# Attention and mixture-of-experts block on one core: 64-row products in one stretch a pair, maxima turned by VectorE and four DMAs

## The chip, the core and the metric

The kernel runs on one core of a Trainium2 chip. A core has TensorE (matrix products, written to PSUM), VectorE, ScalarE and GpSimd (elementwise work), SyncE (SP), which only issues DMAs here, and 16 DMA engines. The engines run their own instruction streams in order and meet at semaphores. The time is device microseconds of one execution, lower is better.

## What is computed

Eight sequences of 256 tokens with 128 features pass one block: cross-attention with 16 heads of 64 and 128 extra memory keys, then a routed feed-forward part (8 experts of 176, 2 chosen, and a shared one of 352). All is float32.

```python
k_ext = concat([k_proj, mk]); v_ext = concat([v_proj, mv])      # 256 + 128 keys
scores = einsum('bhsd,bhtd->bhst', q, k) / sqrt(64)
attn = softmax(scores, axis=-1)
out = einsum('bhst,bhtd->bhsd', attn, v) @ wo_w + wo_b
x = x + tanh(g_xattn) * out                                     # q comes from layernorm(x)
combine = top-2 of softmax(x @ gate_w.T), scaled                # x = layernorm(x) here
g = silu(einsum('td,edf->etf', x, w_gate)) * einsum('td,edf->etf', x, w_up)
y = einsum('te,etd->td', combine, einsum('etf,efd->etd', g, w_down)) + swiglu(x, shared)
x = x + tanh(g_ffn) * y
```

## The kernel before

Attention works in 32 pairs of heads (PAIRS, counted by gp): four blocks of 512 tokens (two sequences each) times eight pairs. A feed-forward part of 56 chunks (4 blocks of 14) follows. Float32 accuracy comes from splitting: an operand is a high part in a rounded format and a low part, and a product is three (high by high, high by low, low by high).

Each engine's order of work is written out by a table: `turns` gives every task a time in units of a pair, sorts by it, and the engine executes the list. Task letters on TensorE for pair gp:
- Q, K (L546) project queries and keys of a pair, three 512-column products each; ScalarE writes the high part (L838, L842), VectorE the low part (L1029, L1034).
- V (L559) projects values, six products of 256 columns; VectorE adds the bias and writes v_sb (L1047).
- M (L574), four a pair: plain scores of 128 queries against 384 keys for both heads, from the high parts only. VectorE takes their maximum (L1056).
- N (L585) turns the four columns of maxima into rows by four products with the identity; ScalarE copies them into `shift` (L848).
- S (L600, L604, L614), three a pair: scores with keys on the partitions. S0 is for the memory keys (L604, six products), S1 and S2 for the token keys (L614, twelve each). Each begins with two products of `top_row` and `shift` (L600) that subtract the maxima. ScalarE takes the exponential into `probs` (L862).
- A (L630, L637) weighs the values with the probabilities into `bank_o`; ScalarE copies it out (L869, task T).
- P (L651), every second pair: sums of the probabilities, which GpSimd has added over the three key blocks (L1331, L1335). VectorE inverts them (L1067, task R), SP spreads them by DMA to r_bc (L452, task B), GpSimd multiplies (L1341, C), then splits o (L1345, B).
- O (L663) projects four pairs, Z, L and G turn a block back, turn its layer norm and give the router's logits; c and x turn context and x of a coming block. All of these stand between Q and K of some pair.

Q, K, V and O use all 128 rows of the array. M and S use 64 rows (the head's width), two heads side by side, and A 128 rows by 64 columns, P 32 columns. M, S, Q, K and V share six PSUM banks in three doubles: S uses doubles 0, 1, 0, M uses 2, 0, 2, 1, and Q, K and V the halves of double 2. `take_double` and `take_single` wait until the reader of what stood in the bank before is done. `probs` has two buffers of a pair each (PSLOT), `o_raw` six (OSLOT).

The feed-forward chunks follow at F0 + FT * chunk: gate and up products (L700), SiLU on ScalarE (L929), product and weight on VectorE (L1187, L1193), high and low part (L937, L1380), down products (L724). The last pairs' normalising, projections and routing are spread between them (the LATE tables). Their weights come in by SP's DMAs (load_down, the gate and up loads) in the attention part.

## Time and profile before

| | before |
|---|---|
| median of 3 runs | 507.63 us (507.61 to 512.73) |
| profiled execution | 509.5 us, its span 507.6 us |
| TensorE products busy | 491.7 us, 97% |
| weight loads busy | 352.9 us, 70% |
| VectorE, ScalarE, GpSimd busy | 349.8, 289.2, 355.6 us |
| chain that ended last | TensorE 80%, VectorE 7%, DMA 4% |

Busy time says how long an engine's instructions ran, with the ends of products modelled. The timeline gives starts, and from one start to the next is what a step took. "Idle before" is the gap ahead of an instruction on its engine and what ended it; "issue" means that nothing in the profile accounts for it. Line numbers are those of the kernel before.

### The profile page before, as it was taken

The numbers are of one execution on the slowest core, as the hardware profiler recorded it, in microseconds if no ns is written. First come the engines' busy times: TensorE is split into PE (matmuls) and PEld (weight loads), VectorE is DVE, ScalarE is ACT, GpSimd is POOL, SyncE is SP. The second block draws the span as 40 slices with busy tenths as digits, with TensorE's granted clock in tenths as the row PEclk, the third lists the DMA queues.
The fourth block names the chain that finished last, engine by engine and source line by source line (L and its number), as shares of the span: only waits on it lengthen the run. The fifth ranks groups of instructions, "written<-read, shape, count | busy, mean of one in ns | idle before, by whom it ended". The sixth has DMA issues, their size and how long they took to land.

```text
span 507.6 us, 9325 instructions
## 1 busy us (share of the span) xinstructions
PE 491.7 (97%) x3463; PEld 352.9 (70%) x3467; DVE 349.8 (69%) x628; ACT 289.2 (57%) x429; POOL 355.6 (70%) x280
## 2 busy tenths in 40 slices
PE   7899999999999999999999999999999999998997
PEld 5666766667676666767666676767667777787885
DVE  3665668557566765766785577777989769668762
ACT  3454556554673655566465655655676674465553
POOL 3263657794498579749866993984999786865663
PEclk9899999999999999999999999999999999999999
DMA  8600000500320150041007303203700610000000
GB/s 289 174 0 2 2 1 9 77 0 1 52 34 2 13 71 1 1 58 28 1 3 133 93 1 47 37 3 49 113 1 1 77 29 0 1 21 1 1 23 21
DMA packets 19517, 18.66 MB, mean 37 GB/s; under 512 B 3224, under 2 KB 14608, under 8 KB 19472
## 3 DMA queue, kind: packets, MB, share of 16 engines
q1 hardware_dynamic: 18272, 15.95, 18.3%
q10 hardware_dynamic: 1200, 2.12, 1.3%
q8 instruction: 28, 0.46, 0.4%
q14 instruction: 17, 0.14, 0.1%
HBM read 8.62 MB, written 1.05 MB: 19 GB/s over the span
## 4 chain that ended last, share of the span: by engine, by line
PE 80%; DVE 7%; DMA 4%; issue 3%; ACT 3%; POOL 1%; SPq 0%; DVEq 0%; ACTq 0%; POOLq 0%
PE double L700 11%; PE bank_o L637 10%; PE double L546 8%; PE double L614 8%; PE double L574 7%; PE bank_o L630 6%; PE double L559 5%; PE bank_o L724 5%; PE double L600 5%; PE double L604 4%; PE bank_o L663 3%; PE bank_s L651 3%; DMA probs<-in_L_xattn_mk 2%; PE double L585 2%; DMA r_bc<-recip 2%
## 5 line engine op out<-in xcount | busy, mean ns | idle before, releaser
L1056 DVE TENSOR_REDUCE nmax<-double 128x2 fp32r<-128x768 f32 x128 | 116.5, 952 | 60.4 <-PE double L574 60.4
L862 ACT ACTIVATE probs<-double 128x1024 f32<-128x1024 f32 x96 | 95.9, 1025 | 41.8 <-PE double L614 31.9
L1331 POOL TENSOR_TENSOR psum_keys<-probs 128x1024 f32<-128x1024 f32 x32 | 76.3, 2385 | 34.1 <-PE bank_s L651 17.3
L1335 POOL TENSOR_TENSOR psum_keys<-psum_keys,probs 128x1024 f32<-128x1024 f32 x32 | 76.8, 2401 | 21.3 <-ACT probs L862 18.2
L1380 POOL TENSOR_TENSOR qk<-ffn_work,qk 128x512 fp32r<-128x512 f32 x42 | 54.5, 1301 | 25.2 <-ACT qk L937 25.0
L1341 POOL TENSOR_TENSOR o_raw<-o_raw,r_bc 128x512 f32<-128x512 f32 x32 | 41.8, 1315 | 34.5 <-DMA r_bc<-recip 34.4
L637 PE MATMUL bank_o<-probs,v_sb 128*64 128x256 f32 x512 | 60.9, 379 | 0.0
L637 PEld LDWEIGHTS bank_o<-probs,v_sb 128*64 128x64 f32 x512 | 36.7, 137 | 32.1 <-issue 14.0
L869 ACT ACTIVATE o_raw<-bank_o 128x512 f32<-128x512 f32 x32 | 19.1, 598 | 69.1 <-PE bank_o L637 66.6
L614 PEld LDWEIGHTS double<-qk 64*128 64x128 f32 x768 | 54.6, 185 | 4.2
L614 PE MATMUL double<-qk 64*128 64x256 f32 x768 | 56.0, 277 | 0.0
L700 PE MATMUL double<-xT,wqk 128*128 128x512 f32 x192 | 54.1, 398 | 0.5 <-DVE v_sb L1187 0.3
L929 ACT ACTIVATE ffn_work<-double 128x512 f32<-128x512 f32 x56 | 33.2, 594 | 31.0 <-PE double L700 30.7
L574 PE MATMUL double<-qk 64*128 64x384 f32 x256 | 42.3, 389 | 5.1 <-DVE qk L1034 2.8
L1029 DVE SCALAR_TENSOR_TENSOR qk<-double,bq,qk 128x512 fp32r<-128x512 f32 x32 | 24.0, 751 | 33.7 <-ACT qk L838 33.7
L724 PE MATMUL bank_o<-qk,wvs 128*128 128x512 f32 x112 | 43.8, 397 | 0.0
L574 PEld LDWEIGHTS double<-qk 64*128 64x128 f32 x256 | 21.0, 184 | 31.4 <-issue 25.5
L600 PE MATMUL double<-shift,top_row 64*128 64x512 f32 x192 | 41.5, 428 | 1.0 <-issue 0.7
L700 PEld LDWEIGHTS double<-xT,wqk 128*128 128x128 f32 x192 | 35.6, 188 | 9.4 <-DVE v_sb L1187 1.2
L1345 POOL TENSOR_TENSOR oT<-o_raw,oT 128x512 fp32r<-128x512 f32 x32 | 41.4, 1306 | 0.0
L700 PE MATMUL double<-xT,cT 128*128 128x512 f32 x144 | 41.0, 393 | 0.0
L1187 DVE TENSOR_TENSOR ffn_work<-double,ffn_work 128x512 f32<-128x512 f32 x42 | 28.7, 686 | 17.2 <-PE double L700 11.7
(174 smaller groups left out, 895.3 us busy)
## 6 DMA issues: line engine op xcount, KB each, us to landing
r_bc<-recip SPq DMA_DIRECT2D x64, 128.0 KB, 3.8
x_tok<-in_x SPq DMA_DIRECT2D x4, 256.0 KB, 5.4
ffn_work<-in_ctx SPq DMA_DIRECT2D x4, 256.0 KB, 8.4
out<-ffn_work SPq DMA_DIRECT2D x3, 256.0 KB, 2.3
ffn_work<-in_L_ffn_w_gate SPq DMA_DIRECT2D x1, 704.0 KB, 6.0
ffn_work<-in_L_ffn_w_up SPq DMA_DIRECT2D x1, 704.0 KB, 6.6
bv_room<-in_L_ffn_w_down SPq DMA_DIRECT2D x8, 88.0 KB, 3.6
probs<-in_L_xattn_wq_w ACTq DMA_DIRECT2D x1, 512.0 KB, 4.0
```

Of the source, the lines that this page charges most:

```text
L574: ins = nc.tensor.matmul(bank[:, hh, 0:T], q_of(gp, 0)[rows, c * P:(c + 1) * P], k_high(gp)[rows, at:at + T], start=True, stop=True)
L600: nc.tensor.matmul(bank[:, hh, :], top_row[heads[hh], :], shift[heads[hh], gp % 2, :], start=True, stop=False)
L614: ins = nc.tensor.matmul(bank[:, hh, cols], keys[rows, :], q_of(gp, qs)[rows, cols], start=False, stop=(bb == BB - 1 and k == 2))
L637: ins = nc.tensor.matmul(bank_o[hh * DK:(hh + 1) * DK, cols], v_sb[:, g % 2, 2 * bb + j - 1, at:at + DK], probs[:, slot, j, hh, cols], sta ...
L700: ins = nc.tensor.matmul(bank, gate_up(w, ws, chunk(n)), xT[:, xs, block(n // NJ)], start=(k == 0), stop=(k == 2))
L724: ins = nc.tensor.matmul(bank_d[:, :], wd_parts[wpart][:, chunk(n), :], hid_parts[:, n % RING, hs, :], start=(n % NJ == 0 and k == 0), sto ...
L862: nc.scalar.activation(probs[:, gp % PSLOT, j, :, :], double_of("S", n)[:, :, :], ACT.Exp).then_inc(att["exped"], 1)
L1056: nc.vector.tensor_reduce(nmax[:, gp % 2, c:c + DK + 1:DK], double_of("M", n)[:, :, 0:T], axis=AX.X, op=ALU.max, negate=True).then_inc(att ...
L1331: nc.gpsimd.tensor_tensor(total, at[:, 0], at[:, 1], ALU.add).then_inc(att["summed1"], 1)
L1335: nc.gpsimd.tensor_tensor(total, total, at[:, 2], ALU.add).then_inc(att["summed"], 1)
L1341: nc.gpsimd.tensor_tensor(o, o, r_bc[:, gp % RSLOT, :], ALU.mult).then_inc(att["normed"], 1)
L1380: nc.gpsimd.tensor_tensor(hid_parts[:, n % RING, 1, :], hid[n % RING], hid_parts[:, n % RING, 0, :].bitcast(F32), ALU.subtract).then_inc(f ...
```

## The change

It does the following, all at once.
- M and S of one stretch stand together: pair gp's S0, S1, S2 and pair gp+1's four M. Weighing of pair gp follows in the same period, then K and Q (in this order), V, and the next stretch. Before, M was in two places, and weighing belonged to the pair before.
- M uses doubles 1, 1, 1, 2, S doubles 0, 2, 0, K and Q the two halves of double 2, V `bank_o`, and c, x, Z, L, G, O a half of double 1.
- N and ScalarE's copy are gone. VectorE keeps the eight columns of maxima in PSUM (double 1, behind the scores), casts them to bfloat16, subtracts to get the rest in bfloat16 too, and turns 32x32 blocks (`turn_maxima`). Four DMAs on SP (`rows_in`) put the rows into `shift`, four rows a head pair in place of one float32 row. `shift` and `top_row` are bfloat16. In S0 the products with `top_row` come after the memory scores instead of ahead.
- `probs` has one buffer; `o_raw` has eight slots, two of them in a new tile `spare`, which also takes what was loaded into the second buffer.
- SP's order is a table too. The last pair's `rows_in` stands ahead of broadcasts 28 to 31 and of the selector; load_down stands ahead of it.
- F0 moves from PAIRS + 0.2 to PAIRS - 0.82: the first gate and up products stand between the last maxima and the last S. They wait for three of the four weight pieces, and a later chunk for the fourth.

```diff
-PSLOT = 2
-OSLOT = 6
+OSLOT = 8
...
-F0 = PAIRS + 0.2
+F0 = PAIRS - 0.82
...
+           "K": [(1, -1.34)], "Q": [(1, -1.27)], "V": [(1, -1.13)],
+           "M": [(1, -1.0), (1, -0.8), (1, -0.69), (1, -0.67)],
+           "S": [(1, 0.02), (1, 0.11), (1, 0.22)], "A": [(1, 0.36), (1, 0.45), (1, 0.54)],
...
+SHORT = [n for n in range(2, PAIRS) if n % NPAIR in (2, 3, 4, 6, 7)]
+LAST_PE = {**{("M", CH * n): n - 0.95 for n in SHORT}, ("Z", NBLK - 2): PAIRS - 1.36, **{("A", 3 * PAIRS - 3 + j): PAIRS - 0.7 + 0.02 * j for j in range(3)}}
...
-        S_DOUBLE, M_DOUBLE = (0, 1, 0), (2, 0, 2, 1)
...
+        S_DOUBLE, M_DOUBLE = (0, 2, 0), (1, 1, 1, 2)
...
+                def rows_in(gp):
+
+                    after(sp, att["turned"], gp)
+
+                    after(sp, att["scored_t"], 3 * (gp - 2) + 2)
+                    for b in range(P // PART):
+                        row = shift[0:1, gp % 2, b * PART:(b + 1) * PART]
+                        dst = bass.AP(row.tensor, row.offset, [[PART * row.ap[0][0], 4], [P, CH], [1, PART]])
+                        sp.dma_start(dst, nmax_t[b * PART:b * PART + 4 * CH, :]).then_inc(row_in[gp % 2], 16)
...
                     if j == 0:
                         for k, (ks, qs) in enumerate(((0, 0), (0, 1), (1, 0))):
                             for hh, rows in enumerate(heads):
-                                ins = nc.tensor.matmul(bank[:, hh, :], mem_k[rows, p, ks, :], q_of(gp, qs)[rows, :],
-                                                       start=False, stop=(k == 2))
+                                nc.tensor.matmul(bank[:, hh, :], mem_k[rows, p, ks, :], q_of(gp, qs)[rows, :],
+                                                 start=(k == 0), stop=False)
+
+                        after(pe, row_in[gp % 2], gp // 2, 16 * P // PART)
...
+                def turn_maxima(gp):
+
+                    whole = nmax_of(gp).rearrange("p (h c) -> p h c", h=2)
+                    part = nmax_2[:, 0:4 * CH].rearrange("p (h k c) -> p h k c", h=2, k=2)
+                    after(dve, att["maxed"], CH * gp + CH - 1)
+                    after(dve, att["turned"], gp - 1)
+                    nc.vector.tensor_copy(part[:, :, 0, :], whole).then_inc(att["parted0"], 1)
+                    after(dve, att["parted0"], gp)
+                    nc.vector.tensor_tensor(part[:, :, 1, :], whole, part[:, :, 0, :], ALU.subtract).then_inc(att["parted1"], 1)
+                    after(dve, att["parted1"], gp)
+
+                    after(dve, row_in[(gp - 1) % 2], (gp - 1) // 2, 16 * P // PART)
+                    nc.vector.transpose(nmax_t[:, :], nmax_2[:, :]).then_inc(att["turned"], 1)
```

How the order changes on TensorE, in a pair of the last block. Before, from the values of one pair on (L559 V, L585 N, L546 Q and K with an output projection L663 between, L600, L604, L614 S, L574 M, L630 and L637 A):

```order
L559 MATMUL double<-wvs,cT 128x256 x6
L585 MATMUL double<-ident_r,nmax 65x128 x4
L546 MATMUL double<-xT,wqk 128x512 x3
L663 MATMUL bank_o<-oT,wo_sb 128x512 x12
L546 MATMUL double<-cT,wqk 128x512 x3
L600 MATMUL double<-shift,top_row 128x512 x2
L604 MATMUL double<-qk,mem_k 128x512 x6
L600 MATMUL double<-shift,top_row 128x512 x2
L614 MATMUL double<-qk 128x256 x12
L574 MATMUL double<-qk 128x384 x4
L630 MATMUL bank_o<-probs,mem_v 64x512 x2
L637 MATMUL bank_o<-probs,v_sb 64x256 x8
```

Behind these rows come four more M, S2 and the next V. After the change (L574 is K and Q there, L587 V, L626, L620 and L642 S, L604 M, L658 and L665 A):

```order
L574 MATMUL double<-cT,wqk 128x512 x3
L574 MATMUL double<-xT,wqk 128x512 x3
L587 MATMUL bank_o<-wvs,cT 128x256 x6
L626 MATMUL double<-qk,mem_k 128x512 x6
L620 MATMUL double<-shift,top_row 128x512 x2
L604 MATMUL double<-qk 128x384 x2
L620 MATMUL double<-shift,top_row 128x512 x2
L642 MATMUL double<-qk 128x256 x12
L604 MATMUL double<-qk 128x384 x2
L620 MATMUL double<-shift,top_row 128x512 x2
L642 MATMUL double<-qk 128x256 x12
L604 MATMUL double<-qk 128x384 x4
```

All 64-row products stand together now, weighing follows them, and the first L604 stands ahead of L626 in three pairs of eight.

On VectorE in the same part. Before (L1056 the maxima, L1047 V's copy, L1029 and L1034 the low parts of q and k; the rest is layer norm statistics):

```order
L1034 SCALAR_TENSOR_TENSOR qk<-double2,bk,qk 128x512
L1056 TENSOR_REDUCE nmax<-double2 128x2
L1056 TENSOR_REDUCE nmax<-double0 128x2
L1088 BN_STATS ln_stat<-x_tok 128x6 x4
L1056 TENSOR_REDUCE nmax<-double2 128x2
L1056 TENSOR_REDUCE nmax<-double1 128x2
L1047 TENSOR_TENSOR v_sb<-double2,bv_room 128x512
```

After (L1065 and L1060 the low parts of k and q, L1089 the maxima, L1078 V's copy, L1098 to L1104 the turn):

```order
L1065 SCALAR_TENSOR_TENSOR qk<-double2,bk,qk 128x512
L1060 SCALAR_TENSOR_TENSOR qk<-double2,bq8,qk 128x512
L1089 TENSOR_REDUCE double1<-double1 128x2
L1078 TENSOR_TENSOR v_sb<-bank_o,bv_room 128x512
L1089 TENSOR_REDUCE double1<-double1 128x2 x2
L1089 TENSOR_REDUCE double1<-double2 128x2
L1098 CAST nmax_2<-double1 128x2x4
L1100 TENSOR_TENSOR nmax_2<-double1,nmax_2 128x2x4
L1104 STREAM_TRANSPOSE nmax_t<-nmax_2 128x32
```

Both low parts and V's copy now stand in front of the maxima, and three small operations behind them. On SP each pair's four row DMAs (L479) are new, between the spreads of the reciprocals (L469):

```order
L479 DMA shift<-nmax_t 4x4x32 x28
L469 DMA r_bc<-recip 64x1x512 x8
L479 DMA shift<-nmax_t 4x4x32 x16
L469 DMA r_bc<-recip 64x1x512 x8
L479 DMA shift<-nmax_t 4x4x32 x16
```

Eight spreads (four pairs' worth) stand in a row, and the next pair's rows behind them.

## Rows read from the trace of the kernel before

**Rows 1.** The page: busy us, share of the span, instructions; TensorE's clock in tenths
```profile
PE 491.7 (97%) x3463; PEld 352.9 (70%) x3467; DVE 349.8 (69%) x628; ACT 289.2 (57%) x429; POOL 355.6 (70%) x280
...
PEclk9899999999999999999999999999999999999999
```

**Rows 2.** Line L585, all: duration ns min/median/max, first and last start us
```profile
L585 PE MATMUL double<-ident_r,nmax x128: 218/224/277, 23.0 to 363.9; 128*65 128x128 f32 x128
```

**Rows 3.** Timeline of TensorE's products, one pair: start us, us, line, tiles, count
```profile
227.62 0.46 PE L585 MATMUL double<-ident_r,nmax 128*65 128x128 f32 x4
227.92 0.90 PE L546 MATMUL double<-xT,wqk 128*128 128x512 f32 x3
228.66 0.95 PE L685 MATMUL bank_o<-gw,x2ln 128*128 128x8 f32 x8
229.46 0.94 PE L546 MATMUL double<-cT,wqk 128*128 128x512 f32 x3
230.34 0.50 PE L600 MATMUL double<-shift,top_row 64*128 64x512 f32 x2
230.68 0.86 PE L604 MATMUL double<-qk,mem_k 64*128 64x512 f32 x6
...
232.32 0.77 PE L574 MATMUL double<-qk 64*128 64x384 f32 x4
233.02 1.08 PE L630 MATMUL bank_o<-probs,mem_v 128*64 128x512 f32 x4
...
235.76 0.62 PE L574 MATMUL double<-qk 64*128 64x384 f32 x4
...
237.26 0.98 PE L559 MATMUL double<-wvs,cT 128*128 128x256 f32 x6
238.12 0.46 PE L585 MATMUL double<-ident_r,nmax 128*65 128x128 f32 x4
```

**Rows 4.** Timeline of TensorE's weight loads, same pair, idle time before in brackets
```profile
230.34 0.19 PEld L600 LDWEIGHTS double<-shift,top_row 64*128 64x128 f32 x2 [0.37 <-issue]
...
232.65 0.18 PEld L574 LDWEIGHTS double<-qk 64*128 64x128 f32 x2 [0.26 <-ACT probs L862]
```

**Rows 5.** Timeline of VectorE, same pair
```profile
229.58 0.75 DVE L1029 SCALAR_TENSOR_TENSOR qk<-double,bq,qk 128x512 fp32r<-128x512 f32 x1 [1.11 <-ACT qk L838]
...
230.46 0.19 DVE L1123 TENSOR_TENSOR route_work<-bank_o,route_work 128x32 f32<-128x32 f32 x1
...
232.70 1.82 DVE L1056 TENSOR_REDUCE nmax<-double 128x2 fp32r<-128x768 f32 x2 [0.79 <-PE double L574]
...
238.27 0.69 DVE L1047 TENSOR_TENSOR v_sb<-double,bv_room 128x512 f32<-128x512 f32 x1 [0.21 <-PE double L559]
```

**Rows 6.** Timeline of ScalarE, same pair
```profile
230.45 0.69 ACT L842 ACTIVATE qk<-double,bk 128x512 fp32r<-128x512 f32 x1 [0.38 <-PE double L546]
231.57 1.02 ACT L862 ACTIVATE probs<-double 128x1024 f32<-128x1024 f32 x1 [0.44 <-PE double L604]
```

**Rows 7.** Groups of instructions by form: busy us, mean ns, idle us before and releasers
```profile
L1335 POOL TENSOR_TENSOR psum_keys<-psum_keys,probs 128x1024 f32<-128x1024 f32 x32 | 76.8, 2401 | 21.3 <-ACT probs L862 18.2
L1331 POOL TENSOR_TENSOR psum_keys<-probs 128x1024 f32<-128x1024 f32 x32 | 76.3, 2385 | 34.1 <-PE bank_s L651 17.3 <-ACT probs L862 16.8
...
L651 PE MATMUL bank_s<-psum_keys,ones_half 128*32 128x512 f32 x128 | 17.0, 605 | 0.0
```

**Rows 8.** Tile r_bc: ns min/median/max of the issues, us to landing
```profile
L452 SPq DMA_DIRECT2D r_bc<-recip x64: 544/594/1336, 86.7 to 403.8; - x64
...
DMA to landing us min/median/max: 3.0/3.8/4.8
```

**Rows 9.** Tensor out: ns min/median/max of the issues, us to landing
```profile
L491 SPq DMA_DIRECT2D out<-ffn_work x5: 372/384/468, 416.0 to 505.2; - x5
...
DMA to landing us min/median/max: 1.9/2.3/2.3
```

**Rows 10.** Line L1208: ns min/median/max
```profile
L1208 DVE CAST v_sb<-comb x4: 782/954/1271, 366.8 to 464.9; 128x32 bf16<-128x32 f32 x4
```

## What the change was predicted to do

> **What bounds the kernel now.** Read the busy shares first: TensorE is busy 97% of the span at the full clock, every other engine about 57 to 70% [rows 1]. So the question for each edit is what it does to TensorE's own stream. Next the turning of the maxima: its 128 small products start between 23.0 and 363.9 us [rows 2], so the 31 periods between the first and the last pair take some 11.0 us each. The rest, some 144 us behind the last one, is the feed-forward part, whose products the diff leaves alone.
>
> Then the timeline of one pair [rows 3]. From the N of one pair (227.62) to the next (238.12) are 10.50 us. The router's eight products take 228.66 to 229.46 of it, so a bare pair is **9.70 us**. The reader is to see two things in it. First, what a product costs in a run of its kind: 0.23 us a 512-column one (0.12 for 256 columns, 0.17 for 384; two heads' 64-row products run side by side and count once). Second, what a change of tile shape costs. K needs 0.88 us (229.46 to 230.34) where 3 x 0.23 = 0.70 would do, and the first 64-row product behind it needs 0.34 for 0.23. The weight loads show why: between shapes they sit idle 0.37 us, put down to "issue", where inside a run they are ahead of the products [rows 4]. I price a change of shape at 0.2 us, 0.1 on either side. A third kind of loss is a real wait: the third score product waited for an exponential [rows 4], and M0+M1 took 0.70 for 2 x 0.17 plus 0.1 at the shape's end, so 0.26 is wait.
>
> **What is removed from a pair.** N goes: 0.30 us (227.62 to 227.92), and about 0.05 in V's end and 0.05 in Q's start, together 0.4. Of four changes of shape (QK to S, M to A, A to M, S to V) three are left (V to 64-row, to A, back to K): 0.2. The unchanged pieces keep their steps: weighing 2.74 with its shape's end (233.02 to 235.76), memory scores 0.70, a token stretch of S 0.95 with its maxima product (together 230.68 to 232.32). The bare pair without any wait is then 9.70 - 0.4 - 0.2 - 0.26 = 8.84; my schedule below, which adds the pieces up one by one, has 8.77. ScalarE's copy of the turned maxima goes too, but ScalarE has room [rows 1].
>
> **What the new order waits for.** Maxima are now taken inside the stretch. VectorE reads 0.21 us behind a product's end, ScalarE the same (K's columns end at 230.24, its copy starts at 230.45) [rows 5, 6]. I lay one pair out with t = 0 at the end of weighing:
> - Products: K 0.2 to 0.9, Q to 1.6, V to 2.31, the 64-row stretch from 2.51.
> - ScalarE writes q's high part 1.8 to 2.49 (0.69 each [rows 6]); VectorE q's low part 2.53 to 3.28, then V's copy 3.2 to 3.89, then maximum 0, 3.82 to 4.77 (0.75, 0.69 and 0.95, each next one 0.07 to 0.08 early, as 2 x 0.95 fit into 1.82 [rows 5]).
> - In 5 of 8 pairs (the table SHORT) the products are memory scores to 3.21, maxima product to 3.44, M0 to 3.61, S1 to 4.56. M1 goes to the same bank and waits for maximum 0: 4.77 + 0.15 = 4.92, to 5.09. S2 ends 6.04; M2 waits for maximum 1 (6.24), 6.39 to 6.56; M3 to 6.73; weighing 6.88 to 9.48. **Waits 0.7, pair 9.48.**
> - In the other 3 M0 comes first and V's copy second: maximum 0 is done by 4.15, and only S2 waits, 0.25, for the exponential of S0 (3.81 to 4.83, 1.02 us [rows 6]). **Pair 9.02.**
>
> Mean 9.31 against 9.70: 0.39 a pair, **12.1 us over 31 periods**. The sums (17.0 us in 16 groups, 1.06 us every second pair [rows 7]), the output projections and other turns stand in both kernels and cancel.
>
> **The new path of the maxima.** Behind M2 at 6.56: two maxima to 8.58, then cast, difference and 32x32 turn, 0.19 each and 0.04 for each wait, by a small operation that reads PSUM (L1123 [rows 5]): done at 9.27, 0.21 before the next t = 0. Then four DMAs on SP's queue. Issues take 0.37 to 0.60 us there, few more [rows 8, 9]; I take 0.45, so the last one is issued at 1.2. Their 16 short runs have no counterpart in the trace: the nearest are the output stores, 1.9 at least [rows 9], and the spreads of the reciprocals, 3.0 to 4.8, median 3.8 [rows 8]. I take 1.9, since those spreads move 128 KB each and this nearly nothing: landed at 3.1. It is needed at 3.21, plus 0.3 where four turns of a tile stand between K and Q (as N's four products took), and 1.1 later in the pairs with sums. So the even stretches (no sums) have 0.1 to 0.5 us of air, the odd ones over 1.1. Queued behind the waiting product are all three S, so nothing of the stretch could run ahead.
> "DMA: Bandwidth & Descriptors" of the Trainium skill, section on the anatomy of one DMA, gives about 2.0 us fixed for a DMA from GpSimd's queue; by that the landing would be 3.2, an estimate.
>
> SP's queue holds the spreads as well. The third and fourth of a group stand ahead of pair 4g+7's DMAs and wait for GpSimd's normalising; that pair's stretch has sums ahead, which covers up to 1.1. I allow **2 us in all** for late rows. probs is now one buffer: exponential 0 of a pair waits for the first sum of the pair before. GpSimd's two sums are 2.4 each [rows 7] from about 5.8 to 10.6, the next exponential 0 starts at 9.48 + 3.6 = 13.1, so GpSimd may be 4.8 late for the first sum before it costs. Moves of normalising by one slot stay inside that: nothing.
>
> **Ends.** At the start pair 0's maxima leave later by the turn and DMAs (0.7 + 3.4) instead of N and ScalarE's copy; V, the memory's turn and memory scores (about 3 us of products) fill it: 1 us lost. At the end the first two feed-forward products and the block's turn stand between the last maxima and the last S, about 2 us of cover on top of the sums and weighing; N is gone there too: 0.5 us won. load_down's ten DMAs go ahead of the last pair's four but are issued 4 to 5 us before (VectorE's v_ready against M3). Sum: -12.1 + 2 + 1 - 0.5 = **-9.6 us**. The profiled execution took 509.5 with a span of 507.6, the median of the runs is 507.63; the difference goes off the median: **498.0 us**.
>
> **Rivals.**
> - *Rows land late* (ends slower). If four DMAs behave like the spreads, 3.8, they are there at 1.2 + 3.8 + 0.15 = 5.15, 1.7 after the even stretches want them and 0.5 after the odd: 16 x 1.7 + 15 x 0.5 = 35 us, 531 in place of 498. It decides from a landing of about 2.7, where 16 stretches lose 0.6 each and the gain is gone. For it: r_bc's minimum is 3.0. Against: their own bytes are most of that. Chance 0.13.
> - *VectorE's turn waits for GpSimd.* Casts from SBUF of 32 elements took 782 to 1271 ns while GpSimd worked [rows 10]. If the turn (SBUF to SBUF) does so too, it is about 0.8 late, the even stretches lose 0.6: 16 x 0.6 = 10 us, **507**, no change. Against: the cast and the difference here read PSUM. Chance 0.12.
> "SBUF — State Buffer" of the Trainium skill, section on who interferes with whom, says that one-source VectorE operations in a two-port mode and GpSimd's exclude each other for a whole instruction, and names copy and cast, not a transpose; the long casts agree with it.
> - *VectorE is no limit* (waits vanish, as each maximum starts sooner than I think): 8.77 a pair, 0.93 x 31 = 29 less, 480. Against: 0.95 us per maximum is in every row. Chance 0.07.
> - *VectorE slower still* (maxima written to PSUM cost more, or q's low part comes later): 0.2 more per pair is 6 us: 504. Chance 0.13.
> - Forecast, 0.55, own range 491 to 503.
>
> **Numbers.** Range 489 to 508: it leaves out the late rows and most of the third. About 1% is what a measurement of this kernel can tell from no change: faster by over 1% (under 502.6) has the forecast, the third rival and a third of the fourth, 0.68; within 1% 0.2; slower 0.12.
>
> **What would show it.** N and L848 gone; bare pairs of 9.0 and 9.5; waits of score products for maxima of 0.3 to 0.4, twice in most pairs; the maxima's products (L620) idle for DMA under 0.2 us, landing near 1.9. Wrong if L620 waits for DMA in most even stretches, if STREAM_TRANSPOSE lasts 0.5 us or more, or if exponentials wait for GpSimd's sums.

## The result, and the profile after

| | before | after |
|---|---|---|
| device time, median | 508.32 us (507.61 to 512.73, 4 runs) | 518.67 us (516.24 to 520.50, 4 runs) |
| profiled execution (span) | 509.5 us (507.6) | 517.47 us (515.7) |
| ratio after/before, 95% interval | | 1.0185 (1.012 to 1.025) |

The kernel became slower by 1.85%. I had forecast 498.0 us, 2% faster, with a range up to 508. The result lies outside the range and on the other side.

The page of the changed kernel: busy us, share of the span and instructions of each engine, and the busy tenths in 40 slices.

```profile
PE 482.9 (94%) x3339; PEld 332.3 (64%) x3339; DVE 367.3 (71%) x726; ACT 274.8 (53%) x397; POOL 355.5 (69%) x280
...
PE   7799999999899999999899999998879999999997
...
PE 55%; DVE 23%; issue 7%; SPq 6%; ACT 4%; DMA 3%; POOL 1%; DVEq 0%; POOLq 0%; ACTq 0%
```

TensorE does 9 us less work than in [rows 1] (the 128 small products of N are gone), in a span 8 us longer. It is idle now at certain places: the slices with an 8 (and the 7s at the start). The third row is the page's chain that ended last; VectorE holds 23% of it and SyncE's queue (SPq) 6%.

Where do the 8 us arise? The first product of weighing marks a pair. Its starts, in the view by line (first and last start) of the changed kernel and of the one before:

```profile
L658 PE MATMUL bank_o<-probs,mem_v x128: 592/618/644, 29.1 to 372.4; 128*64 128x512 f32 x128
```

```profile
L630 PE MATMUL bank_o<-probs,mem_v x128: 592/618/644, 36.0 to 368.6; 128*64 128x512 f32 x128
```

Counted from these starts and that of pair 29's weighing (356.60 in the kernel before, 349.58 in the changed one), the spans split into three:
- Up to the first weighing: 6.9 us sooner. The kernel before has K and Q of the third pair, S0 and S1 of the second and two more M ahead of its first weighing (31.67 to 35.97), so 4.3 us of that is work which the changed kernel does later.
- From there to the weighing of pair 29, 29 periods: 320.6 us before, 320.5 after. Nothing was won, where the forecast had 11.3 us.
- From there to the end: 15.1 us more, 10.8 without the moved work. This is where the changed kernel is slower than the one before.

Take first one bare pair of the change, with no tile's turn, no sums and no output projection in it (TensorE's timeline, weighing of pair 2 to that of pair 3):

```profile
49.14 1.08 PE L658 MATMUL bank_o<-probs,mem_v 128*64 128x512 f32 x4
...
53.38 0.87 PE L587 MATMUL bank_o<-wvs,cT 128*128 128x256 f32 x6
54.18 0.96 PE L626 MATMUL double<-qk,mem_k 64*128 64x512 f32 x6
54.98 0.39 PE L620 MATMUL double<-shift,top_row 64*128 64x512 bf16 x2
55.02 0.53 PE L604 MATMUL double<-qk 64*128 64x384 f32 x2
55.39 0.39 PE L620 MATMUL double<-shift,top_row 64*128 64x512 bf16 x2
55.43 1.06 PE L642 MATMUL double<-qk 64*128 64x256 f32 x12
56.61 0.44 PE L604 MATMUL double<-qk 64*128 64x384 f32 x2
56.89 0.39 PE L620 MATMUL double<-shift,top_row 64*128 64x512 bf16 x2
...
58.65 0.65 PE L658 MATMUL bank_o<-probs,mem_v 128*64 128x512 f32 x2
```

58.65 - 49.14 = 9.51 us: my sum had 9.48 for this kind of pair, and 9.70 for the kernel before [rows 3]. In such a pair the change does what I laid out. The next view is VectorE's timeline of the changed kernel in the pair that lost most, pair 21 (12.4 us bare):

```profile
247.90 2.28 DVE L1199 TENSOR_TENSOR route_work<-iota_sb,route_work 128x32 f32<-128x32 f32 x2
...
250.65 0.97 DVE L1114 RECIPROCAL recip<-bank_s 128x64 f32<-128x64 f32 x2
251.54 0.81 DVE L1012 BATCH_NORM_STATS2 ln_stat<-x_tok 128x6 f32<-128x128 f32 x4
...
252.68 0.53 DVE L1114 RECIPROCAL recip<-bank_s 128x64 f32<-128x64 f32 x1
253.12 0.66 DVE L1065 SCALAR_TENSOR_TENSOR qk<-double,bk,qk 128x512 fp32r<-128x512 f32 x1
253.68 0.69 DVE L1121 TENSOR_TENSOR x2ln<-double,y_half 128x512 f32<-128x512 f32 x1
254.28 0.96 DVE L1114 RECIPROCAL recip<-bank_s 128x64 f32<-128x64 f32 x2
255.16 0.66 DVE L1060 SCALAR_TENSOR_TENSOR qk<-double,bq,qk 128x512 fp32r<-128x512 f32 x1
```

From 247.9 to 255.8 VectorE has no idle time, and q's low part, which frees the bank that S1 takes, ends only then. In front of it stand the router, statistics, five reciprocals and a sum of the block's work (L1121), whose bank M0 takes. The router's comparison (L1199, two operations) holds 2.28 us, beside a sum of GpSimd; in the kernel before, where GpSimd was idle from 245.3 to 247.4 us, the same comparison of the same block (L1154) took 0.28. GpSimd's row of the changed kernel, and VectorE's of the kernel before:

```profile
247.61 2.42 POOL L1378 TENSOR_TENSOR psum_keys<-psum_keys,probs 128x1024 f32<-128x1024 f32 x1
```

```profile
245.73 0.28 DVE L1154 TENSOR_TENSOR route_work<-iota_sb,route_work 128x32 f32<-128x32 f32 x2
```

TensorE's timeline there, and the granted clock by windows (us, busy time and count of PE, PEld, DVE, ACT, POOL, then the clock):

```profile
254.52 0.44 PE L604 MATMUL double<-qk 64*128 64x384 f32 x2 [0.64 <-DVE x2ln L1121]
255.96 0.61 PE L620 MATMUL double<-shift,top_row 64*128 64x512 bf16 x2 [1.00 <-DVE qk L1060]
255.98 1.87 PE L642 MATMUL double<-qk 64*128 64x256 f32 x12
```

```profile
250.00:256.00 6.00, 4.35 (x28) 3.04 (x27) 5.90 (x22) 1.72 (x2) 2.76 (x5) 1.00 0.94 296
256.00:260.00 4.00, 4.00 (x34) 3.46 (x34) 2.31 (x4) 1.26 (x2) 2.92 (x5) 0.58 0.00 0
```

Behind this stall the granted clock is 0.58 for 4 us, most of the time at its lower level of 1.2 GHz, and the same twelve products take 1.87 us where they take 1.06 in the pair above. It is the only such fall inside the attention part of this profile: behind the waits of pairs 11 and 31 (1.4 and 2.2 us, seen below) the windows of 4 us show 1.00.

At the end SyncE's queue stands in the way. Its timeline, TensorE's waits in the last score stretch and the last weighing, and ScalarE's wait:

```profile
355.76 3.02 SPq L469 DMA_DIRECT2D r_bc<-recip  x4
358.82 0.74 SPq L484 DMA_DIRECT2D bv_room<-in_L_ffn_sw_down  x1
359.61 1.18 SPq L487 DMA_DIRECT2D bv_room<-in_L_ffn_sw_down  x1
360.83 5.08 SPq L489 DMA_DIRECT2D bv_room<-in_L_ffn_w_down  x8
366.00 2.32 SPq L479 DMA_DIRECT2D shift<-nmax_t  x4
```

```profile
369.42 0.61 PE L620 MATMUL double<-shift,top_row 64*128 64x512 bf16 x4 [2.19 <-DMA shift<-nmax_t]
...
376.16 1.08 PE L665 MATMUL bank_o<-probs,v_sb 128*64 128x256 f32 x8 [2.27 <-ACT probs L887]
```

```profile
374.89 0.31 ACT L953 ACTIVATE v_sb<-y_half 128x128 bf16<-128x128 f32 x1 [3.10 <-DMA y_half<-in_selector]
375.10 1.01 ACT L887 ACTIVATE probs<-double 128x1024 f32<-128x1024 f32 x1
```

The last maxima were turned at 362.94, but their DMAs are issued from 366.00, behind load_down's ten. TensorE waits 2.2 us. Then ScalarE waits 3.1 us for the selector with the last exponential queued behind that cast, and weighing 2.3 us for that exponential. Of the 10.8 us at the end these two waits are 4.5, pair 30's excess of 1.4 behind q's low part (10.94 bare for 9.5) a third piece, and a fourth that from the end of the last weighing on the changed kernel takes 138.4 us for 136.7, with 1.6 us of feed-forward products already done.

### The profile page after: what moved, and what is told of

It is laid out like the page before. It is cut to its first block, busy times and chain, and to the rows that moved or that the text cites. A ratio compares the mean times of both kernels' runs of the same rounds, so it can differ in the third digit from the quotient of the medians.

```text
span 515.7 us, 9397 instructions
## 1 busy us (share of the span) xinstructions
PE 482.9 (94%) x3339; PEld 332.3 (64%) x3339; DVE 367.3 (71%) x726; ACT 274.8 (53%) x397; POOL 355.5 (69%) x280
## 4 chain that ended last, share of the span: by engine, by line
PE 55%; DVE 23%; issue 7%; SPq 6%; ACT 4%; DMA 3%; POOL 1%; DVEq 0%; POOLq 0%; ACTq 0%
PE double L732 10%; PE bank_o L665 8%; DVE double L1089 7%; PE double L604 6%; PE double L574 6%; PE bank_o L756 5%; PE bank_o L658 4%; PE double L642 4%; SPq L469 2%; PE double L620 2%; PE double L691 2%; PE bank_s L679 2%; SPq L479 2%; PE double L626 2%; DVE qk L1065 2%
## 5 line engine op out<-in xcount | busy, mean ns | idle before, releaser
L1089 DVE TENSOR_REDUCE double<-double 128x2 f32<-128x768 f32 x124 | 116.6, 963 | 34.8 <-PE double L604 34.2
L887 ACT ACTIVATE probs<-double 128x1024 f32<-128x1024 f32 x96 | 97.3, 1026 | 68.3 <-PE double L620 46.2
L642 PE MATMUL double<-qk 64*128 64x256 f32 x768 | 69.8, 313 | 0.0
L665 PE MATMUL bank_o<-probs,v_sb 128*64 128x256 f32 x512 | 60.9, 379 | 2.3 <-ACT probs L887 2.3
L1384 POOL TENSOR_TENSOR o_raw<-o_raw,r_bc 128x512 f32<-128x512 f32 x24 | 30.6, 1283 | 42.5 <-DMA r_bc<-recip 42.5
L665 PEld LDWEIGHTS bank_o<-probs,v_sb 128*64 128x64 f32 x512 | 36.7, 137 | 34.7 <-issue 15.1
L642 PEld LDWEIGHTS double<-qk 64*128 64x128 f32 x768 | 57.4, 191 | 1.9
L604 PE MATMUL double<-qk 64*128 64x384 f32 x256 | 48.1, 408 | 10.3 <-DVE double L1089 1.5
L1065 DVE SCALAR_TENSOR_TENSOR qk<-double,bk,qk 128x512 fp32r<-128x512 f32 x32 | 23.7, 741 | 42.0 <-ACT qk L873 42.0
L896 ACT ACTIVATE o_raw<-bank_o 128x512 f32<-128x512 f32 x24 | 14.4, 600 | 56.5 <-PE bank_o L665 56.5
L620 PE MATMUL double<-shift,top_row 64*128 64x512 bf16 x192 | 36.3, 390 | 7.8 <-DMA shift<-nmax_t 4.0
L604 PEld LDWEIGHTS double<-qk 64*128 64x128 f32 x256 | 22.7, 186 | 24.0 <-DVE double L1089 13.2
L658 PE MATMUL bank_o<-probs,mem_v 128*64 128x512 f32 x128 | 34.5, 618 | 0.0
```

What stands on the lines that cost most here:

```text
L604: ins = nc.tensor.matmul(bank[:, hh, 0:T], q_of(gp, 0)[rows, c * P:(c + 1) * P], k_high(gp)[rows, at:at + T], start=True, stop=True)
L620: ins = nc.tensor.matmul(bank[:, hh, :], top_row[heads[hh], :], shift[heads[hh], gp % 2, :], start=start, stop=stop)
L642: ins = nc.tensor.matmul(bank[:, hh, cols], keys[rows, :], q_of(gp, qs)[rows, cols], start=False, stop=(bb == BB - 1 and k == 2))
L658: ins = nc.tensor.matmul(bank_o[hh * DK:(hh + 1) * DK, :], mem_v[:, h * DK:(h + 1) * DK], probs[:, 0, hh, :], start=True, stop=False)
L665: ins = nc.tensor.matmul(bank_o[hh * DK:(hh + 1) * DK, cols], v_sb[:, g % 2, 2 * bb + j - 1, at:at + DK], probs[:, j, hh, cols], start=Fal ...
L887: nc.scalar.activation(probs[:, j, :, :], double_of("S", n)[:, :, :], ACT.Exp).then_inc(att["exped"], 1)
```

## Experiments

"Bare pair" is the time from one pair's first weighing product to the next pair's, less 1.00 for sums, 2.78 for an output projection, 0.45 for a tile's turn and 0.9 for the router's products where they are in it. Its mean is over pairs 2 to 29 in the kernels with the old order, whose other pairs differ in content, and over pairs 1 to 29 in those with the new one, so that pairs 30 and 31 are in none of these means. The kernel before has 9.75, the changed one 9.78. A pair is named by its score products; beside them stand the products of maxima of the next pair. The ratio is to runs of the kernel before beside the same experiment (medians of 507.9 to 509.0 us); the changed kernel itself ran four times, 516.2 to 520.5, so the time alone can't tell a difference of 1 or 2 us from no change.

| kernel | median us | ratio to before (95%) | mean bare pair |
|---|---|---|---|
| changed | 518.67 | 1.0185 (1.012 to 1.025) | 9.78 |
| e1, selector's cast behind the last exponential | 518.81 | 1.0225 (1.018 to 1.027) | 9.77 |
| e2, last rows ahead of the weights | 516.91 | 1.018 (1.015 to 1.022) | 9.75 |
| e3, VectorE's side work spread out | 523.15 | 1.030 (1.028 to 1.032) | 9.84 |
| e4, spreads behind rows | 517.86 | 1.019 (1.017 to 1.022) | 9.74 |
| c1, four repairs | 521.66 | 1.025 (1.018 to 1.033) | 9.95 |
| c2, and maxima's product first | 515.91 | 1.012 (1.005 to 1.019) | 9.85 |
| p1, rows of the pair before | 519.23 | 1.021 (1.013 to 1.030) | 9.79 |
| h1, half maxima | 506.41 | 0.996 (0.993 to 0.999) | 9.33 |
| hb, half maxima in the kernel before | 503.79 | 0.991 (0.988 to 0.994) | 9.65 |
| g1, short sums | 513.22 | 1.010 (1.006 to 1.013) | 9.65 |
| c3, side work off the path | 504.96 | 0.9925 (0.990 to 0.995) | 9.47 |
| c4, and down weights earlier | 504.60 | 0.990 (0.987 to 0.994) | 9.47 |

**Is VectorE's maximum the bound?** h1 and hb make the same cut in both kernels:

```diff
-nc.vector.tensor_reduce(nmax_of(gp)[...], double_of("M", n)[:, :, 0:T], axis=AX.X, op=ALU.max,
+nc.vector.tensor_reduce(nmax_of(gp)[...], double_of("M", n)[:, :, 0:T // 2], axis=AX.X, op=ALU.max,
```

> The changed kernel, but each maximum is taken over the first 384 of its 768 columns, so the subtracted maxima are not the true ones; nothing else changes. A maximum then takes about 0.55 us for 0.96. Theory A (VectorE's maxima bound the 64-row stretch, and its side work the slow pairs): the waits of the products of maxima go, pairs of about 9.1 for 9.53, and the slow pairs of group ends shrink: 31 x 0.4 = 12 us and more less, about 505. Rival B (TensorE's change of shape and small products bound the stretch): 9.4 and more, at most 4 us less.

> The kernel before the change, but each maximum is taken over the first 384 of its 768 columns (not the true maxima then). The same cut took 12 us off the changed kernel, and 0.7 off its regular pair. Theory A (the old order had other work of TensorE beside VectorE's maxima, and the change has used that cover up): at most 0.26 a pair, the wait that I read between two products of maxima, 4 to 8 us less, 500 to 504. Rival B (VectorE was the bound in both, and the change did not alter that): 12 us less or more, 496 or below.

The maxima by line in h1, then in hb:

```profile
L1089 DVE TENSOR_REDUCE double<-double 128x2 f32<-128x384 f32 x124 | 66.8, 562 | 42.3 <-PE double L604 42.1
```

```profile
L1056 DVE TENSOR_REDUCE nmax<-double 128x2 fp32r<-128x384 f32 x128 | 65.5, 554 | 83.4 <-PE double L574 83.3
```

A maximum takes 0.56 us for 0.96. The changed kernel loses 12.3 us by that, and its regular bare pair falls from 9.51 to 8.83; the kernel before loses 4.2 us. Theory A stands in both, close to its numbers: the old order had other work for TensorE beside the maxima, the new one waits for them. One part of it failed: pair 21 did not shrink (12.37 and 12.35), and pair 27 grew from 9.86 to 11.47, so something other than the maxima holds pair 21. With the regular pair bound by the maxima, whatever else VectorE does ahead of them or of q's low part should cost TensorE time.

**VectorE's side work (e3).**

```diff
-"s": [(8, -3.38)], ... "R": [(4, 4.6), (4, 4.62), (4, 4.64), (4, 4.81), (4, 4.82), (4, 5.6), (4, 5.62), (4, 5.64)]
+"s": [(8, -5.38)], ... "R": [(4, 4.6), (4, 4.62), (4, 4.64), (4, 4.66), (4, 5.6), (4, 5.62), (4, 5.64), (4, 5.66)]
-"H": [..., (8, 20.58), (8, 20.59)]
+"H": [..., (8, 22.58), (8, 22.59)]
```

> The changed kernel with VectorE's side work spread out: the eight reciprocals of a group in two fours ahead of K's low part (before three, two between K's and Q's, three), the statistics of the next block two pairs earlier, the last two steps of the router two pairs later. Theory A (VectorE is full in some pairs, and q's low part and the maxima, so TensorE, wait behind side work: stretches with products of maxima of 1.8 to 2.4 us in pairs 5, 21, 29, 30 for 1.2 elsewhere): those in 5, 21 and 29 fall to about 1.2 and 1.5, 3 us less, about 515.7. Rival B (these stalls are chance, or come from DMAs): same within 0.5 us.

The three pairs behave as A said: pair 5 from 10.23 to 9.54, pair 21 from 12.37 to 9.52, pair 29 from 10.72 to 9.54. Yet the kernel is 4.5 us slower, because pair 23, to which the router's steps were moved, takes 16.45. VectorE's timeline of e3 there:

```profile
268.91 2.25 DVE L1191 TENSOR_SCALAR route_work<-route_work 128x4 f32<-128x4 f32 x1
...
271.29 2.46 DVE L1199 TENSOR_TENSOR route_work<-iota_sb,route_work 128x32 f32<-128x32 f32 x2
273.79 1.19 DVE L1202 TENSOR_TENSOR route_work<-route_work 128x32 f32<-128x32 f32 x1
...
275.11 1.14 DVE L1205 SCALAR_TENSOR_TENSOR comb<-route_work 128x32 f32<-128x32 f32 x1
```

Operations of 4 and 32 elements take 1.1 to 2.4 us (L1199 is two of them). Beside them GpSimd works without a gap:

```profile
268.74 2.39 POOL L1374 TENSOR_TENSOR psum_keys<-probs 128x1024 f32<-128x1024 f32 x1
271.27 2.43 POOL L1378 TENSOR_TENSOR psum_keys<-psum_keys,probs 128x1024 f32<-128x1024 f32 x1
273.66 2.53 POOL L1384 TENSOR_TENSOR o_raw<-o_raw,r_bc 128x512 f32<-128x512 f32 x2
```

The ends agree: L1191 at 271.16 with the first sum at 271.13, L1199 at 273.75 with the second at 273.70, L1205 at 276.25 with the two normalisings at 276.19.

**Does GpSimd do that (g1)?**

```diff
-nc.gpsimd.tensor_tensor(total, probs[:, 0], probs[:, 1], ALU.add)
+nc.gpsimd.tensor_tensor(total[:, :, 0:W], probs[:, 0, :, 0:W], probs[:, 1, :, 0:W], ALU.add)   # W = 128 from pair 2 on
```

> The changed kernel, but from the third pair on GpSimd's two sums of exponentials take 128 of 512 columns of each head, so the denominators are wrong; nothing else changes. A sum then takes some 0.6 us for 2.4. Theory A (side work on VectorE whose operands all lie in SBUF waits for GpSimd's instruction to end: the router's steps, the pieces of the weights): VectorE's operations of 1.2 to 2.4 us in pairs 20 and 28 shrink to 0.15 to 0.3, and pair 21 falls from 12.4 to 10.5 or less, pairs 29 and 30 by 0.5 each: 3 to 5 us less, about 514.5. Rival B (they are long by themselves, or what stalls those pairs is the count of reciprocals): no more than 1 us less.

The router's comparison in the changed kernel and in g1, by line:

```profile
L1199 DVE TENSOR_TENSOR route_work<-iota_sb,route_work 128x32 f32<-128x32 f32 x8 | 5.3, 697 | 0.0
```

```profile
L1199 DVE TENSOR_TENSOR route_work<-iota_sb,route_work 128x32 f32<-128x32 f32 x8 | 1.1, 180 | 0.0
```

697 ns a piece become 180 with VectorE's program unchanged; pair 21 falls from 12.37 to 9.52, pairs 29 and 30 from 10.72 and 10.94 to 9.55 and 9.69, the whole by 5.5 us. Theory A, and a little more than it said.

"SBUF — State Buffer" of the Trainium skill, section "SBUF: two separate sides", says that a VectorE operation with two SBUF inputs shares a pair of ports with a GpSimd operation that reads SBUF, and that whoever starts second waits for the other's whole instruction. These rows agree: L1199 and L1202 have both inputs in SBUF and stretch, while the cast and the difference of the maxima, which read PSUM, kept their 0.17 us. L1191 has one tensor input and stretches too; that is the half on operations with one source, which alone I had used in the prediction. The turn of the maxima, SBUF to SBUF, kept its 0.21 us in all 32 pairs, beside a sum too.

**The rows' queue (e1, e2, e4, p1).**

```diff
@@ e1
-[(F0 + 0.1, "sel", 0)]
+[(F0 + 0.17, "sel", 0)]
@@ e2
-(PAIRS - 1.8, "wd", 0), (PAIRS - 0.9, "sel", 0)
+(PAIRS - 1.37, "wd", 0), (PAIRS - 1.38, "sel", 0)
@@ e4
-"B": [(4, 5.82), (4, 5.83), (4, 6.35), (4, 6.48)]
+"B": [(4, 5.82), (4, 5.83), (4, 6.6), (4, 6.61)]
@@ p1
-shift[heads[hh], gp % 2, :]
+shift[heads[hh], (gp - 1) % 2, :]
```

p1 besides waits for the rows of the pair before, and issues a pair's DMAs only when the score stretches of the pair before are done with their rows.

> The changed kernel with one task of ScalarE moved: the cast of the selector (it waits for a DMA) stands behind the last pair's third exponential, no longer ahead of it. In the changed kernel ScalarE sat 3.1 us before that cast, and the last weighing then waited 2.3 us for the exponential. Theory A (the tail loses time because a wait for a DMA stands ahead of the last exponential on ScalarE): the wait of weighing goes, about 2 us less, some 516.5 for 518.7, if what follows does not wait for the selector instead. Rival B (the tail is bound by the feed-forward part's own chain through ScalarE's table load and VectorE): same time within 0.5 us, since the first hidden activations come no earlier.

> The changed kernel with SyncE's last transfers in another order: the last pair's four DMAs of maxima, then the last two spreads of reciprocals, then the selector, then the ten DMAs of the down weights (before: down weights, maxima, spreads, selector). Theory A (SyncE's queue is what the last stretch waits for: 2.2 us of TensorE behind load_down's issues of some 0.6 us each, and 2.3 us in weighing behind the selector): both waits go, 3.5 to 4.5 us less, about 514.5. Rival B (something else is late then, the down weights or the last sums on GpSimd): at most 1.5 us less.

> The changed kernel with the third and fourth spread of reciprocals of each group behind the DMAs of maxima on SyncE's queue (before ahead of them). Theory A (the rows are late in pairs 7, 11, 27 because spreads that wait for GpSimd's normalising stand ahead of them: 0.8, 1.4 and 0.15 us of TensorE): these waits go, 2 to 2.5 us less, about 516.5. Rival B (the DMAs themselves land late whatever is ahead of them): they stay, no change. Rival C (normalising comes later and GpSimd's sums with it): slower by 1 us or more.

> The changed kernel, but every pair subtracts the maxima of the pair before it (the rows landed a pair ago; the four DMAs are issued as now), so the subtracted maxima are not the true ones. This takes away every wait of TensorE for the rows and nothing else. Theory A (rows are late in four pairs only, 0.8, 1.4, 0.15 and 2.4 us, and the granted clock falls behind the two longest): 4.7 to 7 us less, about 513. Rival B (the path of the rows holds back every stretch): the regular pair falls from 9.53 to 9.3 or less, 10 us or more less.

In the changed kernel the last memory product stood 0.23 us ahead of the rows' product, except in pairs 7 (1.01), 11 (1.59), 27 (0.37) and 31 (2.58). e4 removes the first three, e2 the last, p1 all four: each does to these waits what its theory A said, and this path holds back no other pair. But the time hardly follows: e2 -1.8, e4 -0.8, e1 +0.1, p1 +0.6 us, where A had -2 to -7, and all four medians lie within the changed kernel's own runs. e1 is rival B; e2 and e4 lie between A and B. In p1 one other pair shows a part of why: the pieces of the weights (L1213, there L1214) on VectorE, in the changed kernel and then in p1:

```profile
316.36 3.03 DVE L1213 TENSOR_TENSOR cT<-ffn_work,cT 128x512 fp32r<-128x512 f32 x2
319.31 0.41 DVE L1213 TENSOR_TENSOR wqk<-ffn_work,wqk 128x256 fp32r<-128x256 f32 x1
```

```profile
314.09 4.95 DVE L1214 TENSOR_TENSOR cT<-ffn_work,cT 128x512 fp32r<-128x512 f32 x2
318.96 1.50 DVE L1214 TENSOR_TENSOR wqk<-ffn_work,wqk 128x256 fp32r<-128x256 f32 x1
```

The same three operations, 2 us earlier in the run, meet GpSimd's in another phase and take 3 us more. That pair, 27, grows from 9.86 to 12.62 and eats 2.8 of the 4.6 us that pairs 7, 11 and 31 gave. The rest falls on the next wait: the last weighing of p1 comes sooner to the exponential behind the selector, and waits 4.7 us where it waited 2.3:

```profile
376.78 1.98 PE L666 MATMUL bank_o<-probs,v_sb 128*64 128x256 f32 x8 [4.70 <-ACT probs L888]
```

e1 is the same from the other side: without the wait for the selector the last weighing ends 2.4 us sooner (374.8 for 377.2), and from there to the end it takes 141.0 us for 138.4.

**Repairs together (c1, c2).** c1 is e1, e2, e4 and e3's reciprocals and statistics, but the router's last steps at (8, 20.25) and (8, 20.37), between maxima; c2 is c1 with `SHORT = []`.

> The changed kernel with four repairs: SyncE takes the last pair's rows, then the last spreads, the selector and the down weights; the third and fourth spread of every group stand behind the rows; ScalarE's cast of the selector stands behind the last exponential; VectorE's reciprocals in two fours and the statistics two pairs earlier, and the router's last two steps between maxima of pairs 20 and 28, where GpSimd does nothing (not beside its sums, where the run before this lost 7 us in one pair). Theory A (the change's own mechanism holds, and what it lost are these waits, each longer than 1 us with the granted clock falling behind it): pairs 5, 7, 11, 21, 29 and the end all near 9.5, together 8 to 10 us less, about 509, the time of the kernel before. Rival B (each repair only moves the loss): 514 or more. Neither expects less than 505, since the bare pair of 9.5 is only 0.2 below the 9.7 of before.

> The kernel with four repairs, and the table SHORT emptied, so that the first product of maxima stands ahead of the memory scores, and the first maximum ahead of V's copy, in every pair (now in 3 of 8). Theory A (what I predicted: in this order only the third score product waits; the three pairs of it without a tile's turn measured 9.30 for 9.53 of the others): 0.2 less in pairs 2, 3, 4, 6, 7 of each eight, some 3 us less than the kernel with four repairs. Rival B (the product then waits for q's high part, since a turn or a projection stands between K and Q in those pairs): 9.6 in these, 1 to 2 us more.

c1 is rival B: pairs 5, 7, 11 and the end are repaired, but pairs 21 and 29, where the router's steps now stand in front of maxima, take 14.8 and 16.2. I had read GpSimd as idle there; it was at its low parts, and then at the sums (L1202 of 32 elements: 2.35 us). c2 is 5.7 us faster than c1 where A had 3, for pair 29 fell from 16.2 to 12.7 besides. Its own question got an answer in the pairs: with the product of maxima first, pairs 1, 2, 3 and 5 of each eight (SHORT counts by the maxima in them: 2, 3, 4, 6) take 9.29 for 9.52; pairs 6, 14 and 22, with a tile's turn, keep their 9.6. Worse are pairs 18 and 26, with a turn between K and Q and the maxima of 19 and 27 (10.3 for 9.8), and pair 27 (10.95 for 9.53).

**Side work where it hides (c3, c4).** c3 is c2 with

```diff
@@ VectorE's H, the last two steps of a block
-(8, 20.25), (8, 20.37)
+(8, 20.58), (8, 20.59)
@@ LAST_DVE
+("H", 4): 21.83, ("H", 5): 21.84, ("H", 10): 28.83, ("H", 11): 28.84
@@ VectorE's gu
-(9.4, 5.4, 2.44, 1.4)
+(9.4, 5.4, 2.17, 1.4)
@@ 
-SHORT = []
+SHORT = [19, 27]
@@ LATE_POOL
+("C", PAIRS - 6): 1.82, ("C", PAIRS - 5): 2.6
@@ LATE_ACT
-("fL", 0): 1.25, ("H", PAIRS - 6): 0.9, ("H", PAIRS - 5): 1.9
+("fL", 0): 1.15, ("H", PAIRS - 6): 3.0, ("H", PAIRS - 5): 3.9
```

and c4 is c3 with the down weights and the selector at PAIRS - 1.42 and - 1.43, ahead of the last spreads.

> The kernel with four repairs, and in place of its router steps: the router's last two steps of a block between K's and Q's low parts (pair 21, pair 28), where GpSimd is idle; the third piece of the gate and up weights there too (pair 29); the first product of maxima ahead of the memory scores in all pairs but 19 and 27; and at the end GpSimd's last sums ahead of the last two normalisings, and the first activation of the feed-forward part ahead of the last copy. Theory A (the change's new order has its gain, and what it lost was side work on VectorE's, SyncE's and GpSimd's queues ahead of what TensorE waits for): pairs of 9.3, none over 10.3, and 2 us less at the end: 30 pairs in about 283 us for 294, and 503 to 506 in all, below the 508 of before. Rival B (VectorE's small operations on SBUF meet GpSimd wherever they stand): one or two pairs over 11 remain, 510 or more.

> The kernel with its side work off the path, and SyncE's last transfers in the order rows, selector, down weights, spreads (before: rows, spreads, selector, down weights). In that kernel ScalarE waited 2.9 us for the down weights and 1.5 for the selector, and TensorE lost 0.9, 1.2, 1.5 and 0.9 us in four products of the feed-forward part's start. Theory A (these waits come from SyncE's queue): they shrink, 1.5 to 3 us less, about 503. Rival B (they come from the chain activation, product, high and low part, which starts later than in the old order, since the last exponential is made behind the start of the last weighing): same within 1 us.

c3 takes 504.96 us, as A said, 0.75% below the kernel before (interval 0.5% to 1.0%) and 2.6% below the changed one. Its pairs 1 to 30 take 284.8 us for 294.5, bare, most of them 9.29 or 9.58, none over 10.4. It makes six changes at once, so it shows that the new order can be the faster one, and not what each of them gave. The router's comparison there, and the start of c3's TensorE between two weighings:

```profile
260.29 0.28 DVE L1199 TENSOR_TENSOR route_work<-iota_sb,route_work 128x32 f32<-128x32 f32 x2
```

```profile
50.19 1.08 PE L658 MATMUL bank_o<-probs,mem_v 128*64 128x512 f32 x4
...
59.49 1.08 PE L658 MATMUL bank_o<-probs,mem_v 128*64 128x512 f32 x4
```

c4 removed three waits of TensorE at the start of the feed-forward part (idle for 0.5, 0.8 and 1.1 us in c3) and reaches the first down product 3.1 us sooner after the last weighing, but its median is the same within the intervals, so this theory A is not shown in the time. Its eleven runs reach from 501.8 us, at a mean clock of 1.00, to 507.6 at 0.993.

## Why the prediction was wrong

Step by step, in its own terms:

- **Bare pair before 9.70, N and a change of shape gone.** Right: 9.75 in the mean, and TensorE's busy time fell by 8.8 us.
- **Pairs of the table SHORT, 9.48.** Right where no tile's turn stands in them, 9.51 to 9.54; with a turn 9.6 to 9.8, though its 0.45 is taken off. "VectorE is no limit" was priced at 8.77 a pair; with half maxima it measured 8.83.
- **The other three of eight, 9.02.** Wrong by 0.3: 9.30 without a turn between K and Q, 9.6 with one. M0 waits for q's high part (V's products fill 0.99 or 1.28 for 0.80), and M1 takes 0.40 for the 0.28 of the pair above, where my schedule had only S2 wait.
- **Mean 9.31, 12.1 us over 31 periods.** This is the step that failed. Measured are 9.78 over pairs 1 to 29, 0.47 more, and no gain on the kernel before. The schedule held K, Q, V and the maxima alone, as if each pair were bare for VectorE as it is for TensorE's sum. I subtracted the sums and projections because "they stand in both kernels and cancel", and took the same for VectorE's reciprocals, router, statistics and weights. They don't cancel: the old order had GpSimd idle beside the router's last steps and other products for TensorE beside VectorE's queue. Pairs 5, 21 and 29 lost 0.7, 2.8 and 1.2 us by that, and pair 30 another 1.4. The rest of the 0.47 is not side work: 2.5 us are late rows (pairs 7, 11, 27), and 0.22 a pair is the schedule itself, by the two points above; c3, with the side work out of the way, still has 9.47. It was worked out in the same text that VectorE bounds the stretch; from that it follows that every operation of its queue has a price.
- **Path of the rows.** No wait in 28 of 32 pairs. The turn takes 0.17 + 0.17 + 0.21; four DMAs take 2.3 us to issue where I had 1.8, and land 1.6 us behind the last one's issue where I had 1.9. The allowance of 2 us for late rows was too small: 0.8 + 1.4 + 0.15 + 2.35 = 4.7.
- **load_down "issued 4 to 5 us before" the last rows, and the end, 0.5 us won.** Wrong, and as dear as the first. SyncE reached load_down at 358.8, since spreads stood ahead, and left it at 366.0; the maxima were ready at 362.9. The selector's cast ahead of an exponential I had not looked at. From the weighing of pair 29 on the forecast had some 1.3 us won (two periods and the end), and 10.8 were lost.
- **One buffer of probs costs nothing.** Right for its own wait: none of the idle time of the exponentials is put down to GpSimd.
- **The start, 1 us lost.** Not borne out: weighing starts 6.9 us sooner with 4.3 us of work moved behind it, 2.6 won. Some 1.1 of that is chance, for the first Q and K took 1.63 and 1.29 us in the profile before, at a granted clock of 0.61 from 12 to 16 us, and 0.95 and 0.86 in the changed kernel's; in several other profiles, c2's and e2's among them, it was below full speed between 12 and 24 us, and the new order's first weighing starts anywhere from 29.0 to 32.2.
- **Rivals.** "VectorE's turn waits for GpSimd" had the mechanism at the wrong instruction: the turn keeps its 0.21 us, the router and the weights wait. "VectorE slower still" had the engine, at 0.2 in every pair, not 0.7 to 2.8 us in four of them. None put the two together.

What stays open: what each stall costs in clock was read, not isolated by a run. I had expected of c1 and p1 that the clock falls behind each of the longer waits; in the changed kernel it fell behind pair 21's alone. And of the end's longer time (from the end of the last weighing 139.6 us in c3, with 1.6 us of its products done before, 136.7 in the kernel before) only parts have a name.

## What to carry to other kernels

When a change takes the cover off an engine, lay out that engine's whole queue over a full cycle of side work (here eight pairs), not over one bare pair: shares of 70% said nothing about the four pairs at 100%. Side work on VectorE that reads only SBUF must be placed by what GpSimd does at that moment; shown by short sums, its cost here is up to 2.4 us for an operation of 0.2. And repairs of single waits need not add up: each shifts the phase of the others, so read the pairs one by one and not the total alone.

## What was not expected of the hardware

- A 128x4 operation of VectorE in SBUF took 2.25 us beside GpSimd (L1191 in e3), against its median of 0.17 in the changed kernel; three operations took 3.4 or 6.5 us, depending on a shift of 2 us.
- The granted clock can be low while TensorE is at full work behind a stall: 0.58 from 256 to 260 above, and here in c1, windows of TensorE at 30% busy and then at 100%. Not every stall shows it: in the changed kernel's windows 368 to 372 and 372 to 376 TensorE was busy 2.38 and 1.90 of 4 us, and the clock was 1.00 there and behind.

```profile
340.00:344.00 4.00, 1.20 (x3) 1.01 (x4) 3.86 (x9) 0.00 (x0) 1.60 (x2) 0.63 0.00 0
344.00:348.00 4.00, 4.00 (x12) 3.09 (x11) 1.83 (x4) 0.69 (x1) 0.00 (x0) 0.52 0.01 1
```

- The DMAs of 1 KB from SBUF to SBUF landed some 1.6 us behind the issue of the last of four (read from pair 31: issued from 366.00 to 368.32, the product at 369.42), less than the 1.9 that I took from the output stores [rows 9].
